# Layer 2 of a two-layer graph attention kernel: the two halves of a head's result meet on TensorE instead of on VectorE

### Which function is being tuned?

```
def layer2(x, adj, W, a_src, a_dst, beta_tilde, W_out):      # x: [8, 1024, 128]
    x_proj = einsum('bnd,hdf->bhnf', x, W)                   # 8 heads x 16 features
    e = leaky_relu(e_src[..., :, None] + e_dst[..., None, :], 0.2)
    e = e + softplus(beta_tilde) * log(adj + 1e-6)
    attn = softmax(where(adj > 0, e, -inf), axis=-1)
    h = einsum('bhij,bhjf->bhif', attn, x_proj)              # heads side by side: [8, 1024, 128]
    return h @ W_out.T

x = layernorm(x + elu(layer1(x, adj)))
x = layernorm(x + layer2(x, adj, ...))
```

### What was edited?

`combine` no longer adds the halves. It forms the denominator alone (64 values for each partition), takes its reciprocal, multiplies that by `R1` to have a second factor, and scales each half by its own factor into a table of its own, `hc[1]` and `hc[0]`. `transposes` multiplies each block of both tables by the identity and lets PSUM add the two: 16 f32 matmuls where there were 8 transposes.

```diff
-        hc = sb("hc", [P, NT, D])
+        hc = [sb(f"hc{k}", [P, NT, D]) for k in range(2)]
+        part = sb("part", [P, NT, H])
...
-            kl = Links(dve, k_lnk, 3)
+            kl = Links(dve, k_lnk, 4)
...
-                r = R1[:, :, bass.ds(b * H, H)].unsqueeze(3).to_broadcast([P, NT, H, KW])
-                kl.link(v.tensor_tensor(Sb[:, :, :, 0:KW], Sb[:, :, :, 0:KW], r, ALU.mult))
-                kl.link(v.tensor_tensor(Sb[:, :, :, 0:KW], Sb[:, :, :, 0:KW], Sb[:, :, :, KW:VW], ALU.add))
-                kl.link(v.reciprocal(rden[:].rearrange("p (t h) -> p t h", h=H), Sb[:, :, :, DH]))
-                v.tensor_tensor(hc[:].rearrange("p t (h f) -> p t h f", h=H), Sb[:, :, :, 0:DH],
-                                rden[:].rearrange("p (t h) -> p t h", h=H).unsqueeze(3)
-                                .to_broadcast([P, NT, H, DH]), ALU.mult).then_inc(hc_ok, 1)
+                r = R1[:, :, bass.ds(b * H, H)]
+                rd = rden[:].rearrange("p (t h) -> p t h", h=H)
+                kl.link(v.tensor_tensor(part[:], Sb[:, :, :, DH], r, ALU.mult))
+                kl.link(v.tensor_tensor(part[:], part[:], Sb[:, :, :, KW + DH], ALU.add))
+                kl.link(v.reciprocal(rd, part[:]))
+                share = v.tensor_tensor(part[:], rd, r, ALU.mult)
+                v.tensor_tensor(hc[1][:].rearrange("p t (h f) -> p t h f", h=H), Sb[:, :, :, KW:KW + DH],
+                                rd.unsqueeze(3).to_broadcast([P, NT, H, DH]), ALU.mult)
+                kl.link(share)
+                v.tensor_tensor(hc[0][:].rearrange("p t (h f) -> p t h f", h=H), Sb[:, :, :, 0:DH],
+                                part[:].unsqueeze(3).to_broadcast([P, NT, H, DH]), ALU.mult).then_inc(hc_ok, 1)
...
                 for t in range(NT):
-                    last = nc.tensor.transpose(XT[:, t * P:(t + 1) * P], hc[:, t, :], ident[:])
+                    for k in range(2):
+                        last = mm(XT[:, t * P:(t + 1) * P], hc[k][:, t, :], ident[:], start=k == 0, stop=k == 1)
```

### What does the profiler show before the change?

How to read it: one execution, slowest core, us unless ns; L and a number is a source line. 1 busy time by engine, 2 the same in 40 slices (tenths; PEclk the granted TensorE clock), 3 DMA queues, 4 the chain that set the end, 5 groups by cost and what they waited for, 6 DMA issues and landing times.

```text
span 704.2 us, 24734 instructions
## 1 busy us (share of the span) xinstructions
PE 583.9 (83%) x10612; PEld 558.8 (79%) x10612; DVE 610.2 (87%) x1017; ACT 561.0 (80%) x648; POOL 245.2 (35%) x204
## 2 busy tenths in 40 slices
PE   3768798998898877497897987997997987997963
PEld 3468798898887777397897987997997987997962
DVE  2975788898995699869999999899999999899862
ACT  3856976697683698599999998998998997999600
POOL 5000310220222206146442671742652671655401
PEclk9889999999997999899999998998999998999996
DMA  6700023113206121323242242242252242241021
GB/s 218 219 1 1 13 78 93 47 45 91 62 2 185 33 94 48 107 96 94 92 150 71 90 143 88 85 150 69 88 155 83 76 152 93 86 132 62 3 61 30
DMA packets 57058, 61.35 MB, mean 87 GB/s; under 512 B 5760, under 2 KB 47744, under 8 KB 56960
## 3 DMA queue, kind: packets, MB, share of 16 engines
q1 hardware_dynamic: 39200, 50.90, 22.9%
q10 hardware_dynamic: 17760, 8.95, 4.7%
HBM read 50.66 MB, written 8.65 MB: 84 GB/s over the span
## 4 chain that ended last, share of the span: by engine, by line
DVE 32%; PE 12%; issue 10%; ACT 7%; DVEq 1%; POOLq 0%; ACTq 0%; POOL 0%
DVE Hm L948 11%; DVE C L938 10%; ACT C L572 7%; DVE Sb L977 6%; PE HH L1250 4%; DVE yout L1010 2%; PE HH L1252 2%; PE OUT L1250 1%; DVE Sb L988 1%; DVE Sb L989 1%; PE OUT L1252 1%; DVE stats L803 1%; PE XT L1259 1%; PE HH L1248 1%; PE HH L1269 1%
## 5 line engine op out<-in xcount | busy, mean ns | idle before, releaser
L572 ACT ACTIVATE C<-srow,cmpq 128x1024 uint8<-128x1024 f32 x363 | 378.9, 1138 | 0.7 <-ACT es_row L545 0.7
L948 DVE SCALAR_TENSOR_TENSOR Hm<-C,Gt 128x2048 int32<-128x2048 int32 x64 | 158.3, 2473 | 16.6 <-PE HH L1252 7.7
L1250 PE MATMUL HH<-V,Hm 128*128 128x102 bf16 x2048 | 146.5, 216 | 0.0
L448 POOL TENSOR_TENSOR V<-xp,BD 128x272 f32 (+1 forms) x64 | 77.2, 1227 | 193.6 <-PE HH L1252 174.7
L1250 PE MATMUL OUT<-V,Hm 128*128 128x102 bf16 x2048 | 137.6, 209 | 0.0
L1115 PE MATMUL OUT<-hA,Pt 128*128 128x129 f32 x1024 | 129.5, 283 | 6.8 <-DVE hp L822 6.8
L938 DVE TENSOR_SCALAR C<-srow,cmpq 128x1024 uint8<-128x1024 f32 x149 | 132.5, 935 | 0.1
L1115 PEld LDWEIGHTS OUT<-hA,Pt 128*128 128x128 f32 x1024 | 124.7, 198 | 8.7 <-issue 6.4
L1250 PEld LDWEIGHTS HH<-V,Hm 128*128 128x128 fp8e4 x2048 | 115.7, 100 | 0.0
L1250 PEld LDWEIGHTS OUT<-V,Hm 128*128 128x128 fp8e4 x2048 | 108.4, 97 | 0.2
L1252 PE MATMUL HH<-V,GtN 128*128 128x51 bf16 x2048 | 96.9, 188 | 0.0
(11 more groups left out here) (156 smaller groups left out, 732.1 us busy)
## 6 DMA issues: line engine op xcount, KB each, us to landing
srow<-es_scratch SPq DMA_DIRECT2D x64, 512.0 KB, 3.8
xin<-in_x_dram SPq DMA_DIRECT2D x8, 512.0 KB, 6.4
Pt<-in_adj_dram SPq DMA_DIRECT2D x8, 512.0 KB, 6.1
xres<-in_x_dram SPq DMA_DIRECT2D x8, 512.0 KB, 5.5
xres<-x_scratch ACTq DMA_DIRECT2D x8, 512.0 KB, 6.7
out_dram<-yout ACTq DMA_DIRECT2D x8, 512.0 KB, 3.6
x_scratch<-x1b SPq DMA_DIRECT2D x7, 512.0 KB, 3.8
cmpq<-cmps SPq DMA_DIRECT2D x16, 32.0 KB, 3.4
```

The source lines that it names most:

```text
L448: last = pool.tensor_tensor(v[:, :, e, :, 0].rearrange("p t (k f) -> p t k f", k=2), xp[:, :, bass.ds(n + e, 1), :].to_broadcast([P, NT, 2 ...
L572: last = a.activation(C[h % NC][:, c, :], srow[h % 4][:], ACT.Sigmoid, scale=STEEP, bias=cmpq[h // 4][:, h % 4, 0, c:c + 1])
L948: v.scalar_tensor_tensor(Hm[h % 2][:].rearrange("p t n -> p (t n)").bitcast(I32), C[h % NC][:].rearrange("p t n -> p (t n)").bitcast(I32), ...
L1250: mm(o, Hm[h % 2][:, c, t * P:(t + 1) * P], hi[:, c, :], start=False, stop=False)
```

### What were the times without the change?

| | before |
|---|---|
| time, median of 3 runs | 704.29 us (702.32 to 705.43) |
| profiled execution: its own time, its span | 705.98 us, 704.2 us |
| granted TensorE clock, mean | 0.94 |
| busy share of the span: PE, DVE, ACT, POOL | 83%, 87%, 80%, 35% |
| 488 to 512 us, 24 us: PE, DVE, ACT busy | 24.00, 23.77, 21.18 us |
| 512 to 538 us, 26 us: PE, DVE, ACT busy | 20.69, 25.77, 26.00 us |
| ScalarE idle in front of `hT`, in all | 39.5 us in 5 of 8 cases, 24.99 us of it in the last batch |

### What happened to the run time?

Run time went up by 1.6%.

| | before | after |
|---|---|---|
| time, median of 6 runs | 704.86 us (702.32 to 707.14) | 716.88 us (712.90 to 718.73) |
| ratio to before, 95% interval | | 1.0165 (1.0130 to 1.0199) |
| profiled execution: its own time, its span | 705.98 us, 704.2 us | 712.90 us, 711.1 us |
| granted TensorE clock, mean | 0.940 | 0.939 |
| busy: PE, DVE, ACT | 583.9, 610.2, 561.0 us | 603.9, 595.4, 561.0 us |

The change costs 12.0 us by the medians. The profiled execution after is the lowest of its six runs; against the span of the one before the loss is only 6.9 us, in part because it reached the first `combine` 2.8 us earlier, in a part that the change does not touch. TensorE has 20.0 us more of busy time, VectorE 14.8 us less.

The account below looks back on a forecast made before the run. In layer 2 VectorE and ScalarE were taken as both nearly full, with the chain of waits changing between them. Three batches +3.2, four -2.4 and the tail +1.4 made about +2 us: 706.3 us, range 700.8 to 710.0.

Parts of the forecast that it names:

- VectorE's saving: In layer 2's combine: 4.36 us a batch falls to 3.66, saving 0.7 us, or about 0.6 with additional hand-overs.
- TensorE's part: In the transposes before ScalarE's hT copy: eight more f32 matmuls, 1.07 us a batch at full clock.
- Which batches pay: Layer 2 batches: three end about 1.1 us later (+3.2 us); four whose chain runs through combine gain (-2.4 us).
- The path: In a batch: added matmuls delay ScalarE's hT copy, its gapless comparisons then release VectorE's mask; end about 1.1 us later.
- The end: After the last head, all serial: +2.0 us for transposes at the low clock, -0.6 for combine, together +1.4 us.
- The other side: VectorE paces every batch, ScalarE's four C buffers absorb later hT: -4.2 us, tail +1.4, 701.5 us; no separate chance given.

Follow-up runs that it names:

- TensorE's part alone: Against the kernel before: each block of hc multiplied by the identity twice as a plain f32 product, combine unchanged; 716.81 us, ratio 1.0161.

### Why was the prediction wrong?

The forecast was 706.3 us, 700.8 to 710.0, most likely no difference; measured were 716.88 us, slower by 1.65%. The main cause is that a plain f32 product costs TensorE about 1.8 times what a transpose of the same block does, so that TensorE's block in each batch grew by 2.75 us and not by 1.07. With this longer block alone, and VectorE's instructions as before, the kernel took 716.81 us; with the new combine and 16 transposes in place of the 16 products (which leaves out the sum of the halves) it took 705.89 us, against 705.46 us of the kernel before beside both.

**VectorE's saving, forecast at 0.7 us a batch by durations, 0.6 with hand-overs: about right in size.** The work on 64 elements took 225 to 278 ns each (estimate: 220), so the durations add up to 0.60 us less. The last `combine`, from its start to the end of its last instruction, took 3.71 us instead of 4.47, 0.76 less: the hand-overs did not cost time but gave some back. With VectorE's part alone (half of the output left out, 8 transposes) the kernel took 697.08 us, 8.4 us less than before. So at the old length of the block the saving does count; that it comes out larger than eight times 0.76 us is not explained in full.

**TensorE's part, forecast as eight more matmuls at the price of the eight transposes, 1.07 us a batch: the step that failed.** The size of this term was off by a factor of 2.6 (eight transposes became sixteen products, each at a higher price): the block grew by 2.75 us, from 1.07 to 3.82. The forecast used the row of the transposes as the price of a product. Other rows of the kernel before already had the true price. The view of a line's instructions, for the transposes (8 for each of 8 batches) and for one tile of the output projection (4 f32 products for each of 8 batches, so 32):

```profile
L1259 PE MATMUL XT<-ident,hc x64: 272/273/473, 327.9 to 687.5; 128*128 128x128 f32 x64
```

```profile
L1272 PE MATMUL HH<-WoT,hT x64: 272/275/417, 345.0 to 692.3; 128*128 128x128 f32 x64
```

and after, for 16 products in each of 8 batches, so 128:

```profile
L1265 PE MATMUL XT<-ident,hc x256: 274/275/582, 325.1 to 696.5; 128*128 128x128 f32 x128
```

64 transposes leave 64 records, 32 products leave 64, and 128 products 256. A duration of 273 or 275 ns says nothing, since the records overlap; count and total do: 1.07 / 8 = 134 ns for a transpose, 3.82 / 16 = 239 ns for a product. The chain view of the kernel before has the four products of one tile of the projection, and two groups of the heads' products with 102 and with 51 columns:

```profile
658.51 0.89 PE HH L1272 x8
...
660.34 0.37 PE OUT L1250 x8
660.71 0.21 PE OUT L1252 x8
```

So a product of the projection took 0.89 / 4 = 222 ns. The Trainium skill (FP8 and Floating Point Precision, section TensorE Precision Notes) says that true FP32 makes four passes through the array. By the two groups of the heads a column costs about 0.4 ns, and four passes of 128 columns would be some 200 ns, an estimate; the 222 and 239 ns of the trace agree roughly, though a product leaves two records and not four. The transpose, with one record and 134 ns, does not pay that price.

**Which batches pay, forecast as three losing 1.1 us and four gaining 0.6: wrong.** The first and the last period between two `combine` gained 0.7 and 0.8 us. The five between them lost 9.7 us together (271.1 against 261.5), 1.9 us each. With the longer block alone they take the same 271.1 us, so in them VectorE's saving was worth nothing at all: with the whole change VectorE idled 21.7 us in front of its masks from 400 to 640 us where it had idled 4.0. The forecast read VectorE's full busy share as a reason that its saving counts in some batches; but the slack of its masks to TensorE was small (before, the head that frees the buffer of the mask at 497.22 us ended at about 495.6 us, 1.6 us earlier), and 2.75 us of added block used it up.

**The path, forecast as TensorE's block, then ScalarE's `hT` copy and comparisons, then a mask of VectorE: half right.** In one batch ScalarE waited 5.73 us for the block where it had waited 3.02, and a mask of VectorE then waited 2.07 us for ScalarE. But with that copy moved one head later, the whole change took 716.10 us: ScalarE's wait fell to 0.83 us and the mask waited 2.05 us for TensorE's heads instead. The block delays both, and neither path alone is the cause.

**The end, forecast +1.4 us: +1.5 us, by errors that cancel, which is luck.** The block there costs 4.3 us more, not 2.0 (6.24 against 1.97 us), `combine` saves 0.8 us, and 2.1 us come back since the longer block outlasts the low clock: the projection behind it runs at a granted 1.00 where it ran at a mean of 0.64. The last amount is itself partly chance: in three more kernels that still have the 8 transposes there, the time from the block's start to VectorE's reading of the projection was 6.4 to 7.1 us, and 7.5 in the kernel before.

**The other side, forecast as a VectorE that paces every batch and 701.5 us:** it did not hold for the whole change. With the block at its old length and VectorE's part alone the kernel did get faster, by 8.4 us; with the longer block VectorE waits, and the saving of the middle batches is gone.

**How far the forecast would have held at its own price:** with 16 transposes, a block of 1.95 us, the kernel was 0.4 us slower (interval -1.4 to +1.6 us) where +2 us had been forecast. That speaks for the price as the step that failed. It does not confirm the rest: in that kernel's profile the end was 1.2 us shorter where 1.4 us more had been forecast.

What stays open: from 8 to 16 transposes the block grows by 0.88 us, yet the five middle periods grow by 8.7 us, nearly twice the 4.4 us of the added time; from 16 transposes to 16 products it grows by 1.87 us and they grow by 7.9, less than the 9.4. The coupling of the engines is not a plain sum. One part of it is in the traces: VectorE's comparisons, unchanged, took 929 ns on average from 320 us on before and 894 to 901 ns in five of the other profiles, that with TensorE's part alone among them, as fewer of them were held up beside GpSimd (33 to 36 took over 760 ns where before it was 40; with GpSimd idle each takes 733 to 757 ns). How much of the time each such shift makes was not measured.

### What carries over to other kernels?

When work moves from an elementwise engine to TensorE, price the new instruction by a row of its own form, and count its records: an f32 transpose is not the price of an f32 product, which leaves two records here and takes 239 against 134 ns. Where three engines are all nearly full in the same stretch (here 89, 98 and 94% for TensorE, VectorE and ScalarE from 400 to 640 us), time added to one is paid as soon as the slack of the others to it is gone, and a saving on another can then be worth nothing. A wait that shows one releaser may have a second one right behind it; move the first away before it is called the path.

### What did the runs show of the hardware?

- An f32 product of 128x128 by 128x128 leaves two records and takes 239 ns in a row of 16 at a granted clock of 1.00; the same block as a transpose leaves one and takes 122 (16 in a row, 1.95 us) to 134 ns (8 in a row, 1.07 us).
- At the end of the launch, after 4.83 us of an idle TensorE (5.60 before), the block of 32 records ran at a granted 0.50 and then a mean of 0.71, and what followed it at 1.00; behind the block of 8 the following 5.5 us had a mean of 0.64. A part of a slow block's cost is given back by what runs behind it, 2.1 us between these two executions.
- VectorE's comparison (128x1024, f32 to uint8) took 733 to 757 ns with GpSimd idle, in all eight profiles; all that took over 760 ns, up to 1721, ran beside an instruction of GpSimd. A pass over 128x1088 f32 took 1292 ns alone and 2.10 us beside two of GpSimd's. Not every instruction beside GpSimd is slower.
- Operations of VectorE on 128x64 f32 took 272 to 278 ns where an operand is read with a stride from `Sb`, and 225 ns where both are dense or nearly so (`rden` and `R1`).
